# Masking four of the nine TensorE-masked key tiles on VectorE instead: a two-layer graph-attention kernel

## The chip, the cores and the metric

The kernel runs on one core of a Trainium2 chip. Its engines are TensorE (PE in the profile, PEld for its weight loads), VectorE (DVE), ScalarE (ACT), GpSimd (POOL) and SyncE (SP); each runs its own instruction stream and they meet through semaphores. The metric is the device time of one execution in microseconds (us).

## The reference

There are 4096 nodes with 512 features, and a dense 0/1 adjacency matrix `adj` of 4096 x 4096. Two graph-attention layers follow one another, each with a layer norm and a ReLU in front and a residual sum behind. The second one is the one that the change touches:

```python
h = jnp.maximum(_layernorm(x, axis=-1), 0.0)
keys, queries, values = ...                      # 8 heads of 64
atts = jnp.einsum('hqk,hmk->hqm', queries, keys) / key_dim ** 0.5
atts = atts - 1e+16 * (1.0 - adj)[None, :, :]    # the mask
atts = jax.nn.softmax(atts, axis=-1)
x = x + jnp.einsum('hqm,hmk,hko->qo', atts, values, Wo)
```

For every head and every query the scores against all 4096 keys are exponentiated, those without an edge are zeroed, and the rest is divided by its sum and multiplied with the values.

## The kernel before

The first layer and the projections of the second take the first 990 us. Behind them stands the attention of layer 2, and the change lies in it alone.

Attention runs over 8 blocks of 512 queries (`qb`), in each over 4 pairs of heads (`r`), and in each pair over 32 key tiles of 128 keys (`kt`). One tile of a pair is 128 keys x 2 heads x 512 queries, so each elementwise instruction on it is 128 partitions x 1024 floats. What happens to a tile depends on a table of tile numbers:

- A *shared* tile (23 of 32). TensorE makes the scores in PSUM (L1249: two heads, three half-precision products each). ScalarE takes the exponential in place (L674). VectorE multiplies it by the byte mask and writes it to one of four buffers `prob` in SBUF (L1060). From there TensorE multiplies it with the values (L1285), and GpSimd adds it to `pool_sum`, both inputs and the output in SBUF (L501; the first add of a pair, which takes two tiles at once, is L497).
- An *own* tile (9 of 32: `OWN`). TensorE adds four more matmuls that push the scores without an edge far below zero (`block_out`, L1263). ScalarE takes the exponential twice, once to SBUF as input of the values product (L673, `own_prob`, two buffers) and once in place in PSUM (L674). VectorE adds the copy in PSUM to its own sum `own_sum` in SBUF (L1010; the first of a pair is a scaling, L1007). The mask tile has to be inverted for it, once per block, by ScalarE (`flip`, L658), and the values of own tiles carry the factor 64 of the mask's bytes already.

So GpSimd and VectorE each hold a part of the softmax denominator. At tile 1 of the next pair VectorE joins them (`join`, L1017: it waits for the last GpSimd add, then adds `pool_sum` to `own_sum`), TensorE sums over the keys (L1294, behind tile 3), and VectorE inverts the result in four pieces behind tiles 6, 8, 10 and 13 (L1024), multiplies behind tile 14 (L1030) and makes the low half behind tile 17 (L1034). The first GpSimd add of a pair waits for the join of the pair before.

TensorE works in groups of two tiles, the order being written out in the code: scores of tiles a and a+1, `block_out` if a+1 is an own tile (own tiles are always the second of a group), then the values of tiles a-2 and a-1. There are three score buffers, so the scores of tile a+3 wait until VectorE is done with tile a. VectorE's mask of a shared tile waits until TensorE and GpSimd have both finished with the tile that had its `prob` buffer before, the fourth last shared one. In the first pair of each block but the first, four output products of the block before (L1269) stand between the tiles, each with an addition by VectorE (L1039).

Of the kernel before, what the change touches and what calls it, by code (L numbers as in the profile page):

```python
# [65 lines left out]
PB = 4  # L66
OB = 2

OWN = (5, 9, 11, 15, 17, 19, 25, 29, 31)
SHARED = [k for k in range(N // P) if k not in OWN]  # L70
BLOCKED = -2.0 ** 120
KB = 1024


def graph_layers(nc, x, adj, w0, a_dst, wk, wq, wv, wo, out):
    ctx = ExitStack()
    with ctx:
# [3 lines left out]
        def sem(name):  # L81
            return ctx.enter_context(nc.semaphore(name))
# [139 lines left out]
        mask_in = [sem(f"mask_in{c}") for c in range(CH)]  # L222
        s_ready, s_exp, p_masked, pv_done, den_done = (sem(n) for n in ("s_ready", "s_exp", "p_masked", "pv_done", "den_done"))
        divided, ot_high = sem("divided"), sem("ot_high")
        pool_added, sums_joined = sem("pool_added"), sem("sums_joined")
        o_copied, rden_done, ot_done, wo_done, out_ready = (sem(n) for n in ("o_copied", "rden_done", "ot_done", "wo_done", "out_ready"))
        xo_in = [sem(f"xo_in{b}") for b in range(2)]
# [4 lines left out]

        PRODUCTS = [(a, b, c) for c in range(FC) for a, b in ((0, 0), (0, 1), (1, 0))]
        STEPS = PAIRS * NT
        POOL_ADDS = len(SHARED) - 1

        def shared_place(k):

            return k // NT * len(SHARED) + SHARED.index(k % NT)
# [209 lines left out]
        @block.gpsimd  # L449
        def _(pool):  # L450
            nc.gpsimd.memset(identf[:, :], 0.0).then_inc(zeroed, 1)
            nc.gpsimd.memset(identb[:, :], 0.0).then_inc(zeroed, 1)
            nc.gpsimd.memset(onesf[:, :], 1.0).then_inc(consts_ready, 1)
            nc.gpsimd.memset(eps_c, EPS).then_inc(consts_ready, 1)
            nc.gpsimd.memset(esplit[:, :, 2, :], 0.0).then_inc(e_zero, 1)
            nc.gpsimd.memset(vscale[:, :], 1.0).then_inc(zeroed, 1)
            pool.wait_ge(zeroed, 3)
            for kt in OWN:
                nc.gpsimd.memset(vscale[:, kt:kt + 1], float(EDGE_BYTE)).then_inc(consts_ready, 1)
            for m in (identf, identb):  # L460
                nc.gpsimd.affine_select(out=m[:, :], in_=m[:, :], compare_op=ALU.not_equal, fill=1.0, base=0,
                                        pattern=[[-1, P]], channel_multiplier=1).then_inc(consts_ready, 1)

            pool.wait_ge(w_abs, 4)
            nc.gpsimd.partition_all_reduce(wmax_all, wmax, P, RMAX).then_inc(w_max, 1)
            for m in range(4):
                pool.wait_ge(w_hi, m + 1)
                nc.gpsimd.tensor_tensor(wsplit[:, m, 1, :], wf[:, m, :], wsplit[:, m, 0, :], ALU.subtract).then_inc(w_lo, 1)  # L470


            pool.wait_ge(ext_done, 3)
            nc.gpsimd.partition_all_reduce(ext_all[:, :], ext[:, :], P, RMAX).then_inc(ext_all_done, 1)


            pool.sem_inc(d_sq, 4)
            with pool.Fori(0, NB) as g:
                for idx in range(8):
                    pool.wait_ge(d_hi, g * 8 + idx + 1)  # L480
                    pool.wait_ge(d_nrm, g * 8 + idx + 1)
                    high = projected(g, idx, 0)
                    nc.gpsimd.tensor_tensor(sq[:, idx % 2, :], high, high, ALU.mult).then_inc(d_sq, 1)  # L483
            pool.wait_ge(d_nm2, 2)
            nc.gpsimd.partition_all_reduce(nm2_all, nm2, P, RMAX).then_inc(d_nm2_all, 1)


            pool.sem_inc(pool_added, POOL_ADDS)
            for qb in range(NB):
                for r in range(PAIRS):  # L490
                    pair = PAIRS * qb + r
                    for n in range(1, len(SHARED)):
                        k = r * NT + SHARED[n]
                        pool.wait_ge(p_masked, STEPS * (qb + 1) + k + 1)
                        if n == 1:
                            pool.wait_ge(sums_joined, pair + 1)
                            nc.gpsimd.tensor_tensor(pool_sum, prob[:, (shared_place(k) - 1) % PB, :, :],  # L497
                                                    prob[:, shared_place(k) % PB, :, :], ALU.add).then_inc(pool_added, 1)
                        else:
                            pool.wait_ge(pool_added, POOL_ADDS * (pair + 1) + n - 1)  # L500
                            nc.gpsimd.tensor_tensor(pool_sum, pool_sum, prob[:, shared_place(k) % PB, :, :], ALU.add).then_inc(pool_added, 1)  # L501
# [190 lines left out]
        def _(dve):  # L692
# [306 lines left out]
            dve.sem_inc(ot_done, 1)  # L999
            dve.sem_inc(sums_joined, 1)  # L1000

            def add_own(qb, k, sc):

                pair = PAIRS * qb + k // NT
                if k % NT == OWN[0]:
                    dve.wait_ge(den_done, pair + 1)
                    nc.vector.tensor_scalar(own_sum, sc, float(EDGE_BYTE), None, ALU.mult).then_inc(p_masked, 1)  # L1007
                else:
                    dve.wait_ge(p_masked, STEPS * (qb + 1) + own_tile(own_place(k) - 1) + 1)
                    nc.vector.scalar_tensor_tensor(out=own_sum, in0=sc, scalar=float(EDGE_BYTE), in1=own_sum,  # L1010
                                                   op0=ALU.mult, op1=ALU.add).then_inc(p_masked, 1)

# [29 lines left out]
            def masks(qb, first):  # L1042
                for at, (kind, k) in enumerate(ring):
# [8 lines left out]
                    if kt in OWN:  # L1052
                        add_own(qb, k, score[at % SB][:, :, :])
                    else:
                        place = shared_place(k)
                        used = shared_tile(place - PB)
                        if place >= PB or not first:
                            dve.wait_ge(pv_done, PB + STEPS * qb + used + 1)
                        dve.wait_ge(pool_added, POOL_ADDS * (PAIRS * qb + used // NT + 1) + max(SHARED.index(used % NT), 1))
                        nc.vector.tensor_tensor(prob[:, place % PB, :, :].rearrange("p h (t n) -> p h t n", t=TB),  # L1060
                                                score[at % SB][:, :, :].rearrange("p h (t n) -> p h t n", t=TB),
                                                mask[:, :, kt // 2, :, kt % 2].unsqueeze(1).broadcast_to([P, 2, TB, P]), ALU.mult).then_inc(p_masked, 1)
                    if r or not first:
                        done = (qb, r - 1) if r else (qb - 1, PAIRS - 1)
                        if kt == JOIN:
                            join(*done)
                        if kt in INVERT:
                            invert(*done, INVERT.index(kt))
                        if kt == DIVIDE:
                            divide(*done)  # L1070
                        if kt == LOW:
                            attention_low(*done)
# [296 lines left out]
```

## Time and profile before

| what | value |
|---|---|
| time, median of 3 runs | 2926.96 us (2923.38 to 2929.61) |
| the profiled execution: its time | 2931.93 us |
| the profiled execution: its span | 2930.1 us |
| busy share of the span: PE, DVE, ACT, POOL | 96%, 68%, 59%, 60% |
| tile masks on VectorE (L1060) | 736 of 1221 ns |
| own-tile additions on VectorE (L1010) | 256 of 1225 ns |
| additions on GpSimd (L501) | 672 of 2357 ns |

The busy shares are averages over the whole program; GpSimd does nearly nothing in the first third of it, so its 60% says little on the attention stage. The chain of waits is followed back from the last instruction and tells which engine's work set the end in each stretch. The rows for the attention stage stand in the section after the next.

### The profile page before, as it was taken

The numbers are of one execution on the slowest core, as the hardware profiler recorded it, in microseconds if no ns is written. First come the engines' busy times: TensorE is split into PE (matmuls) and PEld (weight loads), VectorE is DVE, ScalarE is ACT, GpSimd is POOL, SyncE is SP. The second block draws the span as 40 slices with busy tenths as digits, with TensorE's granted clock in tenths as the row PEclk, the third lists the DMA queues.
The fourth block names the chain that finished last, engine by engine and source line by source line (L and its number), as shares of the span: only waits on it lengthen the run. The fifth ranks groups of instructions, "written<-read, shape, count | busy, mean of one in ns | idle before, by whom it ended". The sixth has DMA issues, their size and how long they took to land.

```text
span 2930.1 us, 43327 instructions
## 1 busy us (share of the span) xinstructions
PE 2813.4 (96%) x16688; PEld 1034.0 (35%) x16704; DVE 1995.5 (68%) x2282; ACT 1722.6 (59%) x1672; POOL 1745.5 (60%) x796
## 2 busy tenths in 40 slices
PE   7876999998999899999999999999999999999997
PEld 3333444444444323333333333333333333333332
DVE  7885555543444477777777777776777776777775
ACT  2420000001232588878878878887887887887785
POOL 0200000000222488979979988997987997898885
PEclk9888999998999999999999999999999999999998
DMA  7239887762001100100010010010010001001000
GB/s 218 74 79 262 252 252 252 252 193 80 37 33 40 51 5 8 40 26 5 30 40 5 19 40 15 12 33 26 8 40 26 5 26 44 4 19 38 18 1 22
DMA packets 156046, 192.69 MB, mean 66 GB/s; under 512 B 90704, under 2 KB 107088, under 8 KB 154832
## 3 DMA queue, kind: packets, MB, share of 16 engines
q1 hardware_dynamic: 88272, 173.30, 17.3%
q10 hardware_dynamic: 67584, 16.79, 3.6%
q8 instruction: 128, 2.10, 0.3%
q14 instruction: 62, 0.51, 0.1%
HBM read 127.14 MB, written 46.14 MB: 59 GB/s over the span
## 4 chain that ended last, share of the span: by engine, by line
PE 70%; POOL 16%; DVE 5%; issue 5%; ACT 2%; DMA 1%; POOLq 0%; DVEq 0%; SPq 0%; ACTq 0%
PE bank L1285 20%; PE score L1249 16%; POOL work L501 16%; PE score L1133 15%; PE score L1213 6%; PE score L1263 4%; PE score L1201 3%; PE score L1269 3%; DVE work L1060 2%; ACT score L674 1%; PE bank L1294 1%; PE score L1115 1%; DMA work<-work 1%; DVE nodes L851 1%; DVE wide L855 1%
## 5 line engine op out<-in xcount | busy, mean ns | idle before, releaser
L501 POOL TENSOR_TENSOR work<-work 128x1024 f32<-128x1024 f32 x672 | 1584.0, 2357 | 186.4 <-DVE work L1060 102.9
L674 ACT ACTIVATE score<-score,small 128x1024 f32<-128x1024 f32 x1024 | 1183.1, 1175 | 309.9 <-PE score L1249 309.4
L1060 DVE TENSOR_TENSOR work<-score,wide 128x1024 f32<-128x1024 f32 x736 | 884.3, 1221 | 203.5 <-ACT score L674 173.2
L1249 PE MATMUL score<-wide 64*128 64x512 f16 x6144 | 763.3, 379 | 12.3 <-DVE work L1060 9.8
L1285 PE MATMUL bank<-work,nodes 128*64 128x512 f32 x2944 | 732.9, 602 | 0.0
L1133 PE MATMUL score<-wide,work 128*128 128x512 f16 x2048 | 473.8, 379 | 44.5 <-DVE work L911 26.7
L483 POOL TENSOR_TENSOR wide<-wide 128x512 bf16 (+1 forms) x64 | 66.4, 1039 | 742.8 <-issue 550.5
L1249 PEld LDWEIGHTS score<-wide 64*128 64x128 f16 x6144 | 253.7, 94 | 684.8 <-issue 257.7
L1010 DVE SCALAR_TENSOR_TENSOR work<-score,work 128x1024 f32<-128x1024 f32 x256 | 313.5, 1225 | 209.9 <-ACT score L674 208.9
L673 ACT ACTIVATE wide<-score,small 128x1024 f32<-128x1024 f32 x288 | 347.2, 1205 | 35.3 <-PE score L1263 31.6
L1285 PE MATMUL bank<-wide,nodes 128*64 128x512 f32 x1152 | 295.6, 592 | 0.0
L1285 PEld LDWEIGHTS bank<-work,nodes 128*64 128x64 f32 x2944 | 187.4, 136 | 277.3 <-issue 193.4
L603 ACT ACT_TABLE_LOAD x1 | 1.3, 1283 | 434.8 <-issue 434.8
L1133 PEld LDWEIGHTS score<-wide,work 128*128 128x128 fp8e4 x2048 | 125.4, 96 | 169.7 <-DVE work L911 27.0
L1213 PE MATMUL score<-wide,work 128*128 128x512 f16 x768 | 174.9, 381 | 5.0 <-POOL wide L483 4.2
L1263 PE MATMUL score<-wide,work 128*64 128x512 fp8e4 x1152 | 179.2, 391 | 0.0
L1134 PE MATMUL score<-work 128*128 128x24 f16 x1024 | 178.8, 175 | 0.0
L1134 PEld LDWEIGHTS score<-work 128*128 128x128 fp8e4 x1024 | 99.0, 97 | 124.8 <-issue 3.6
L1285 PEld LDWEIGHTS bank<-wide,nodes 128*64 128x64 f32 x1152 | 81.9, 137 | 162.1 <-issue 160.7
L1115 PE MATMUL score<-wide 128*128 128x512 f32 x256 | 123.6, 630 | 3.6 <-ACT nodes L541 3.6
L905 DVE TENSOR_REDUCE small<-score 128x8 f32<-128x24 f32 x32 | 5.8, 182 | 177.9 <-PE score L1134 177.9
L1024 DVE RECIPROCAL bank<-bank 128x128 f32<-128x128 f32 x128 | 121.9, 955 | 2.2 <-PE bank L1294 2.2
(109 smaller groups left out, 1638.9 us busy)
## 6 DMA issues: line engine op xcount, KB each, us to landing
work<-in_adj_dram SPq DMA_DIRECT2D x128, 512.0 KB, 6.8
adjt_dram<-work SPq DMA_DIRECT2D x32, 512.0 KB, 4.5
wide<-adjt_dram SPq DMA_DIRECT2D x32, 512.0 KB, 3.5
nodes<-in_x_dram SPq DMA_DIRECT2D x8, 1024.0 KB, 12.1
work<-in_x_dram SPq DMA_DIRECT2D x32, 256.0 KB, 4.2
x_dram<-nodes SPq DMA_DIRECT2D x32, 256.0 KB, 3.5
q_dram<-wide SPq DMA_DIRECT2D x32, 256.0 KB, 2.0
wide<-q_dram SPq DMA_DIRECT2D x32, 256.0 KB, 2.6
```

Source lines behind the costliest of these rows:

```text
L501: nc.gpsimd.tensor_tensor(pool_sum, pool_sum, prob[:, shared_place(k) % PB, :, :], ALU.add).then_inc(pool_added, 1)
L673: nc.scalar.activation(own_prob[place % OB], sc, ACT.Exp, bias=neg_shift, scale=alpha).then_inc(own_exp, 1)
L674: nc.scalar.activation(sc, sc, ACT.Exp, bias=neg_shift, scale=alpha).then_inc(s_exp, 1)
L1010: nc.vector.scalar_tensor_tensor(out=own_sum, in0=sc, scalar=float(EDGE_BYTE), in1=own_sum, op0=ALU.mult, op1=ALU.add).then_inc(p_masked, 1)
L1060: nc.vector.tensor_tensor(prob[:, place % PB, :, :].rearrange("p h (t n) -> p h t n", t=TB), score[at % SB][:, :, :].rearrange("p h (t n) ...
L1115: last = nc.tensor.matmul(bank[2 + j % 2], hta[:, j % 2, c, :], w0_sb[:, c, :], start=c == 0, stop=c == FC - 1)
L1133: nc.tensor.matmul(bank[u], w, emx_parts[:, k, s, :], start=first and s == 0, stop=last_k and s == parts - 1)
L1134: return nc.tensor.matmul(bank[2 + u][:, 0:3 * H], w, e_parts[:, k, :, :].rearrange("p s h -> p (s h)"), start=first, stop=last_k)
L1213: last = nc.tensor.matmul(bank[4 + idx % 2], w[:, ws, c, pair * P:(pair + 1) * P], htd[:, u, hs, c, :], start=n == 0, stop=n == len(PRODUC ...
L1249: last = nc.tensor.matmul(score[buf][:, e, :], keys[rows, ks, r, kt * P:(kt + 1) * P], qs[r][rows, s, :], start=n == 0, stop=n == 2 and kt ...
L1263: last = nc.tensor.matmul(score[buf][cols, e, :], blocker[:, cols], mask_float[:, :, kt // 2, :, kt % 2], start=False, stop=True)
L1285: last = nc.tensor.matmul(bank[6][e * HD:(e + 1) * HD, :], nodes[:, kt, (2 * r + e) * HD:(2 * r + e + 1) * HD], p[:, e, :], start=kt == 0, ...
```

## The change

Four of the nine own tiles of each pair, 9, 15, 19 and 29, become shared ones. Four shared tiles, 8, 14, 21 and 28, are no longer added by GpSimd: VectorE masks them like any shared tile and then adds the masked tile from `prob` to its `own_sum` by an instruction of its own. GpSimd adds 23 tiles of each pair in 22 instructions, as before. The sums on VectorE are made in the order of the tiles.

```diff
-OWN = (5, 9, 11, 15, 17, 19, 25, 29, 31)
+OWN = (5, 11, 17, 25, 31)
 SHARED = [k for k in range(N // P) if k not in OWN]
+
+DVE_SUMS = (8, 14, 21, 28)
+POOL_SUMS = [k for k in SHARED if k not in DVE_SUMS]
...
-        POOL_ADDS = len(SHARED) - 1
+        POOL_ADDS = len(POOL_SUMS) - 1
+        SUMS = sorted(OWN + DVE_SUMS)
...
-                    for n in range(1, len(SHARED)):
-                        k = r * NT + SHARED[n]
+                    for n in range(1, len(POOL_SUMS)):
+                        k = r * NT + POOL_SUMS[n]
...
+            def summed_before(qb, k):
+
+                other = SUMS[SUMS.index(k % NT) - 1]
+                if other in OWN:
+                    dve.wait_ge(p_masked, STEPS * (qb + 1) + k // NT * NT + other + 1)
+                else:
+                    dve.wait_ge(dve_added, len(DVE_SUMS) * PAIRS * qb + dve_place(k // NT * NT + other) + 1)
+
+            def add_shared(qb, k):
+
+                dve.wait_ge(p_masked, STEPS * (qb + 1) + k + 1)
+                summed_before(qb, k)
+                nc.vector.tensor_tensor(own_sum, own_sum, prob[:, shared_place(k) % PB, :, :], ALU.add).then_inc(dve_added, 1)
...
-                    dve.wait_ge(p_masked, STEPS * (qb + 1) + own_tile(own_place(k) - 1) + 1)
+                    summed_before(qb, k)
...
-                        dve.wait_ge(pool_added, POOL_ADDS * (PAIRS * qb + used // NT + 1) + max(SHARED.index(used % NT), 1))
+                        if used % NT in POOL_SUMS:
+                            dve.wait_ge(pool_added, POOL_ADDS * (PAIRS * qb + used // NT + 1) + max(POOL_SUMS.index(used % NT), 1))
+                        else:
+                            dve.wait_ge(dve_added, len(DVE_SUMS) * PAIRS * qb + dve_place(used) + 1)
                         nc.vector.tensor_tensor(prob[:, place % PB, :, :].rearrange("p h (t n) -> p h t n", t=TB),
                                                 score[at % SB][:, :, :].rearrange("p h (t n) -> p h t n", t=TB),
                                                 mask[:, :, kt // 2, :, kt % 2].unsqueeze(1).broadcast_to([P, 2, TB, P]), ALU.mult).then_inc(p_masked, 1)
+                        if kt in DVE_SUMS:
+                            add_shared(qb, k)
```

On VectorE, before, from tile 7 to tile 15 of the second pair of the first block (L1060 masks a tile, L1010 adds an own tile, L1024 is an inversion piece, L1030 the division):

```order
L1060 TENSOR_TENSOR work<-score,wide 128x1024 x2
L1024 RECIPROCAL bank<-bank 128x128
L1010 SCALAR_TENSOR_TENSOR work<-score,work 128x1024
L1060 TENSOR_TENSOR work<-score,wide 128x1024
L1024 RECIPROCAL bank<-bank 128x128
L1010 SCALAR_TENSOR_TENSOR work<-score,work 128x1024
L1060 TENSOR_TENSOR work<-score,wide 128x1024 x2
L1024 RECIPROCAL bank<-bank 128x128
L1060 TENSOR_TENSOR work<-score,wide 128x1024
L1030 TENSOR_TENSOR bank<-work,bank 128x512
L1010 SCALAR_TENSOR_TENSOR work<-score,work 128x1024
```

The same stretch after the change (line numbers are 22 to 25 higher: L1085 masks, L1022 is the new addition, L1032 adds an own tile, L1046 inverts, L1052 divides), to the masks of tiles 15 and 16:

```order
L1085 TENSOR_TENSOR work<-score,wide 128x1024 x2
L1022 TENSOR_TENSOR work<-work 128x1024
L1046 RECIPROCAL bank<-bank 128x128
L1085 TENSOR_TENSOR work<-score,wide 128x1024 x2
L1046 RECIPROCAL bank<-bank 128x128
L1032 SCALAR_TENSOR_TENSOR work<-score,work 128x1024
L1085 TENSOR_TENSOR work<-score,wide 128x1024 x2
L1046 RECIPROCAL bank<-bank 128x128
L1085 TENSOR_TENSOR work<-score,wide 128x1024
L1022 TENSOR_TENSOR work<-work 128x1024
L1052 TENSOR_TENSOR bank<-work,bank 128x512
L1085 TENSOR_TENSOR work<-score,wide 128x1024 x2
```

The additions of own tiles 9 and 15 have become masks, and a new instruction stands behind the masks of tiles 8 and 14, ahead of an inversion piece and of the division, each of which stands ahead of the next tile's mask.

On TensorE, before, the groups of tiles 6 to 11 of the same pair (L1249 scores of two tiles, L1263 `block_out`, L1285 values, two rows where one of the two tiles is read from `own_prob`, which lies in `wide`):

```order
L1249 MATMUL score<-wide 128x512 x12
L1285 MATMUL bank<-work,nodes 64x512 x2
L1285 MATMUL bank<-wide,nodes 64x512 x2
L1249 MATMUL score<-wide 128x512 x12
L1263 MATMUL score<-wide,work 64x512 x4
L1285 MATMUL bank<-work,nodes 64x512 x4
L1249 MATMUL score<-wide 128x512 x12
L1263 MATMUL score<-wide,work 64x512 x4
L1285 MATMUL bank<-work,nodes 64x512 x2
L1285 MATMUL bank<-wide,nodes 64x512 x2
```

And after it (L1276 scores, L1290 `block_out`, L1312 values):

```order
L1276 MATMUL score<-wide 128x512 x12
L1312 MATMUL bank<-work,nodes 64x512 x2
L1312 MATMUL bank<-wide,nodes 64x512 x2
L1276 MATMUL score<-wide 128x512 x12
L1312 MATMUL bank<-work,nodes 64x512 x4
L1276 MATMUL score<-wide 128x512 x12
L1290 MATMUL score<-wide,work 64x512 x4
L1312 MATMUL bank<-work,nodes 64x512 x4
```

The four `block_out` matmuls of tile 9 are gone, and the values of tile 9 read `prob`, which VectorE writes, where they read `own_prob`, which ScalarE wrote. On ScalarE the second exponential of the four tiles and their `flip` go.

## Rows read from the trace of the kernel before

**Rows 1.** The page: busy shares, and the chain's shares by engine.

```profile
PE 2813.4 (96%) x16688; PEld 1034.0 (35%) x16704; DVE 1995.5 (68%) x2282; ACT 1722.6 (59%) x1672; POOL 1745.5 (60%) x796
...
PE 70%; POOL 16%; DVE 5%; issue 5%; ACT 2%; DMA 1%; POOLq 0%; DVEq 0%; SPq 0%; ACTq 0%
```

**Rows 2.** Busy time in a stretch of the attention stage; the last three: clock, DMA share, GB/s.

```profile
1000.00:2000.00 1000.00, 996.92 (x6209) 315.09 (x6208) 745.95 (x663) 819.13 (x764) 871.18 (x370) 1.00 0.07 22
```

**Rows 3.** GpSimd in order of time: start, length, instructions, [idle before <- releaser].

```profile
1467.87 2.35 POOL L497 TENSOR_TENSOR work<-work 128x1024 f32<-128x1024 f32 x1 [1.47 <-DVE work L1017]
...
1506.39 4.86 POOL L501 TENSOR_TENSOR work<-work 128x1024 f32<-128x1024 f32 x2 [2.96 <-DVE work L1060]
...
1536.13 2.36 POOL L497 TENSOR_TENSOR work<-work 128x1024 f32<-128x1024 f32 x1 [3.40 <-DVE work L1017]
1538.63 27.36 POOL L501 TENSOR_TENSOR work<-work 128x1024 f32<-128x1024 f32 x11
1566.39 2.35 POOL L501 TENSOR_TENSOR work<-work 128x1024 f32<-128x1024 f32 x1 [0.41 <-DVE work L1060]
1569.32 22.36 POOL L501 TENSOR_TENSOR work<-work 128x1024 f32<-128x1024 f32 x9 [0.57 <-DVE work L1060]
1593.15 2.36 POOL L497 TENSOR_TENSOR work<-work 128x1024 f32<-128x1024 f32 x1 [1.47 <-DVE work L1017]
```

**Rows 4.** The chain of waits in order of time: start, length, what.

```profile
1553.13 1.87 PE bank L1285 x8
1555.00 1.40 PE score L1249 x12
1556.40 0.55 PE score L1263 x4
1556.95 1.72 PE bank L1285 x8
...
1566.01 0.77 PE score L1249 x6
```

**Rows 5.** VectorE in order of time, the end of the last pair.

```profile
2903.38 1.23 DVE L1017 TENSOR_TENSOR work<-work 128x1024 f32<-128x1024 f32 x1 [3.36 <-POOL work L501]
```

**Rows 6.** The page's groups: busy, mean ns of one | idle before, releaser.

```profile
L501 POOL TENSOR_TENSOR work<-work 128x1024 f32<-128x1024 f32 x672 | 1584.0, 2357 | 186.4 <-DVE work L1060 102.9
L1060 DVE TENSOR_TENSOR work<-score,wide 128x1024 f32<-128x1024 f32 x736 | 884.3, 1221 | 203.5 <-ACT score L674 173.2
L1010 DVE SCALAR_TENSOR_TENSOR work<-score,work 128x1024 f32<-128x1024 f32 x256 | 313.5, 1225 | 209.9 <-ACT score L674 208.9
L673 ACT ACTIVATE wide<-score,small 128x1024 f32<-128x1024 f32 x288 | 347.2, 1205 | 35.3 <-PE score L1263 31.6
```

**Rows 7.** The groups of the attention stage by line.

```profile
L1017 DVE TENSOR_TENSOR work<-work 128x1024 f32<-128x1024 f32 x30 | 36.7, 1223 | 10.3 <-POOL work L501 9.5
```

**Rows 8.** GpSimd in order of time, in the first layer.

```profile
98.29 4.08 POOL L470 TENSOR_TENSOR wide<-wide 128x2048 f16<-128x2048 f32 x1 [10.73 <-ACT wide L538]
105.99 4.07 POOL L470 TENSOR_TENSOR wide<-wide 128x2048 f16<-128x2048 f32 x1 [3.62 <-ACT wide L538]
```

**Rows 9.** VectorE in order of time, in the same stretch.

```profile
98.82 4.09 DVE L733 TENSOR_TENSOR wide<-nodes,wide 128x512 f32<-128x512 f32 x1
...
107.09 3.51 DVE L733 TENSOR_TENSOR wide<-nodes,wide 128x512 f32<-128x512 f32 x1
```

**Rows 10.** All of line L733: shortest, median, longest in ns, starts, form.

```profile
L733 DVE TENSOR_TENSOR wide<-nodes,wide x32: 676/691/4493, 24.2 to 166.2; 128x512 f32<-128x512 f32 x32
```

**Rows 11.** All engines in order of time, tiles 7 to 14 of a pair.

```profile
1602.16 2.49 DVE L1060 TENSOR_TENSOR work<-score,wide 128x1024 f32<-128x1024 f32 x2
...
1604.57 0.95 DVE L1024 RECIPROCAL bank<-bank 128x128 f32<-128x128 f32 x1
...
1605.02 1.47 PE L1249 MATMUL score<-wide 64*128 64x512 f16 x12
...
1611.96 1.47 PE L1249 MATMUL score<-wide 64*128 64x512 f16 x12
...
1614.03 1.23 DVE L1060 TENSOR_TENSOR work<-score,wide 128x1024 f32<-128x1024 f32 x1
```

More of the change, by code:

```diff
@@ L224, in graph_layers @@
         divided, ot_high = sem("divided"), sem("ot_high")
+        dve_added = sem("dve_added")
         pool_added, sums_joined = sem("pool_added"), sem("sums_joined")
@@ L496, in _ @@
                             pool.wait_ge(sums_joined, pair + 1)
-                            nc.gpsimd.tensor_tensor(pool_sum, prob[:, (shared_place(k) - 1) % PB, :, :],
+                            nc.gpsimd.tensor_tensor(pool_sum, prob[:, shared_place(r * NT + POOL_SUMS[0]) % PB, :, :],
                                                     prob[:, shared_place(k) % PB, :, :], ALU.add).then_inc(pool_added, 1)
@@ L1000, in _, with dve_place @@
             dve.sem_inc(sums_joined, 1)
+            def dve_place(k):
+                return k // NT * len(DVE_SUMS) + DVE_SUMS.index(k % NT)
+            def summed_before(qb, k):
[8 more added lines that the diff above has]
+                nc.vector.tensor_tensor(own_sum, own_sum, prob[:, shared_place(k) % PB, :, :], ALU.add).then_inc(dve_added, 1)
             def add_own(qb, k, sc):
```

## The prediction

> **What bounds the kernel now.** I read the page's busy shares and its chain of waits first, then the attention stage by a stretch of it, then GpSimd in order of time, and last the places where VectorE and GpSimd touch the same memory. TensorE looks like the bound: 96% busy, and 70% of the chain; but GpSimd holds 16% of it, with 60% busy [rows 1]. In the attention stage alone GpSimd is busy 871 of 1000 us, more than VectorE (746) and ScalarE (819) [rows 2]. The order of time shows why. A pair without output products starts every 57.02 us (1536.13 to 1593.15), and in it GpSimd adds nearly without a break [rows 3]. Eleven adds take 27.36 us, so from start to start one takes (27.36 - 2.36) / 10 = 2.50 us, 2.36 of work and 0.14 between. Then come 0.41 and 0.57 us of idleness, 0.27 and 0.43 above that 0.14: GpSimd was short of a masked tile for 0.70 us in all. At the end 1.47 us pass before the next pair's first add, during the join. 21 x 2.50 + 2.36 + 1.47 = 56.33 us, plus 0.70, is the pair. The chain follows it: TensorE's groups up to the scores of tile 20, then GpSimd to the join [rows 3, 4]. So TensorE has the first two thirds of a pair, by 0.70 us, and GpSimd would set it at 56.33 us if TensorE were any faster. In a pair with output products (68.26 us, 1467.87 to 1536.13) GpSimd waits for tiles, up to 2.96 us at once, and TensorE is the bound [rows 3]. There are 32 pairs: 7 with output products, the very first, and 24 that GpSimd shares, the last one among them, since its join waits 3.36 us for GpSimd [rows 5].
>
> **What TensorE gains.** A group of two shared tiles costs 1.87 + 1.40 = 3.27 us, one with `block_out` 1.40 + 0.55 + 1.72 = 3.67 [rows 4]: 0.40 us for each of the four tiles, 1.60 us a pair. In the 24 pairs only 0.70 of it can be had, then GpSimd's 56.33 stands. ScalarE's 1.2 us less per tile [rows 6] lie beside other work, as do the inversions of mask tiles that go.
>
> **What VectorE pays.** An own tile's addition (1225 ns) becomes a mask (1221 ns): nothing [rows 6]. The four new additions are the cost. By length one would be 1.22 us, as the join, which has the same two inputs in SBUF [rows 7]; but the join runs while GpSimd waits for it. VectorE's masks and own-tile additions, with one input in PSUM, keep 1.22 us while GpSimd adds [rows 6]. What happens to a VectorE addition with two SBUF inputs beside a GpSimd instruction is seen in the first layer. L733 takes 691 ns as a rule and 4493 at most [rows 10]. One began at 98.82, 0.53 us into a GpSimd subtraction that ran from 98.29 to 102.37, and ended at 102.91, 0.54 behind it; another began at 107.09 and ended at 110.60, 0.54 behind GpSimd's end at 110.06 [rows 8, 9]. So it stood until GpSimd was through, and then its 512 elements took 0.54 us. The new additions have 1024: 1.08 us behind the end of the add that GpSimd is at.
>
> Does GpSimd stand in its turn while VectorE adds? No row shows GpSimd coming second. The bounds are 0 and the 1.08 us less the 0.14 for which GpSimd pauses anyway: 0.94 us an addition. I take 0.94: what these rows show is one of the two keeping the other out for a whole instruction, and I see no reason why this should be one-sided. VectorE, waiting already, gets in during the 0.14.
>
> The Trainium skill (SBUF — State Buffer, section "Who interferes with whom") says that a VectorE instruction with two SBUF inputs and a GpSimd instruction that reads SBUF compete for one read interface, and that the order of issue decides which of them blocks. The rows above agree for VectorE coming second (4.09 instead of 0.69 us); for GpSimd coming second no row here speaks, and by that rule the sum below stands, while without it that of the rival in which GpSimd is not held would.
>
> **Two places in a pair,** with the pair from 1593.15 on. GpSimd's fifth add runs from 1593.15 + 4 x 2.50 = 1603.15 to 1605.51. Mask 8 ends at 1602.16 + 2.49 = 1604.65 [rows 11], so the addition of tile 8 stands until 1605.51 and ends at 1606.59; GpSimd's sixth add, due at 1605.65, starts at 1606.59. Queued behind it on VectorE are the inversion piece (1604.57 before [rows 11], now about 1606.5) and mask 9, 0.86 us later, done at 1608.6. GpSimd wants tile 9 as its seventh add, at 1603.15 + 5.00 + 0.94 = 1609.1: in time. TensorE wants it earlier. The next group began at 1605.02 before [rows 11], now 0.40 sooner, 1604.62, and the values of tile 9 are due 1.40 + 0.55 + 0.86 later, at 1607.4: TensorE waits 1.2 us.
>
> At tile 14 it is a matter of phase. The values of tile 9 start at 1608.65 and take 0.95, the group from 1609.6 takes 3.27, so the scores of tile 14 start at 1612.87. Before, mask 14 started 2.07 us behind them (1614.03 against 1611.96 [rows 11]), so now it runs from 1614.94 to 1616.2. GpSimd's ninth add runs, 0.94 late, from 1614.09 to 1616.45, and its tenth is due at 1616.59. The addition of tile 14 is thus there 0.25 us before the ninth ends and 0.4 us before the tenth starts: it gets in between and ends at 1617.5. The division and mask 15 follow to 1619.2; GpSimd wants tile 15 at 1620.0, and TensorE waits for it 0.3 us. Behind tiles 21 and 28 an addition may stand up to 2.36 us, but GpSimd has masked tiles in hand there, and loses its 0.94 each.
>
> **The sum.** In each of the 24 pairs -0.70 + 4 x 0.94 = +3.06 us, 73 us. In the 7 output pairs TensorE gains 1.60 and waits 1.2 + 0.3, and behind tile 20 an output product covers each addition: nothing. The first pair and the end: nothing. The profiled execution took 2931.93 us; with 73 it would be 3005. It is 5 us above the median of the runs, so I predict 3000 us.
>
> **Rivals.**
> The addition of tile 14 misses the gap. Then it stands until the tenth add ends at 1618.95, ends at 1620.0, mask 15 at 1621.85, and GpSimd starves 1.85 us more in each of the 24 pairs, TensorE in the seven output pairs about 2.6: 44 + 18 us more, 3062. For it speaks how narrow 0.4 us is; against it that all durations here repeat to some hundredths.
> GpSimd is not held. Then 56.33 stays, and the additions only wait. Mask 9 is about 0.5 late for GpSimd's 1608.15, and the addition of tile 14 falls right on the start of the tenth add, so tile 15 is late by up to 2.75: between -0.2 and +2.55 us a pair, -5 to +61, about 2955 in the middle. Against it is that nothing in the rows makes the standing one-sided.
> The other side: no standing at all, each addition 1.22 us wherever it falls. Then mask 9 is done at 1608.0 and mask 15 some 0.5 us late for GpSimd: -0.70 + 0.5 in the 24 pairs, -1.60 + 0.6 + 0.4 in the 7, -9 us together, 2918, and -30 at best if nothing is late. It decides if the new line's mean is under 1.3 us while GpSimd works; the two long L733 speak against it.
> More than one addition finds no tile in hand behind it: above 3070.
>
> **How the numbers follow.** The forecast has 0.50 (its own range 2988 to 3018), tile 14 late 0.22, GpSimd not held 0.15, no standing 0.06, worse 0.07. Leaving out the last, the no-standing case and the lower half of the third, 0.2 together, the range is 2965 to 3072. About 0.2% (6 us) is what a measurement of this kernel can tell from no change. Faster by more has the no-standing case's 0.05 and a corner of the third, 0.06; within it 0.03; slower 0.91.
>
> **What would show it.** The new line on VectorE with 1.2 to 3.4 us where GpSimd works, each ending about 1.08 us behind the end of a GpSimd add, and the next GpSimd add 0.94 us late. First adds of pairs without output products about 60.1 us apart (62 if tile 14 misses the gap, 56 to 59 if GpSimd isn't held); those with output products still about 68.3. TensorE waiting for VectorE before the values of tiles 9 and 15. I am wrong if the new line has a flat 1.22 us, or if the pairs with outputs grow as much as the others.

## The result and the profile after

The changed kernel takes 3018.5 us (median of four runs, 3017.4 to 3020.4) against 2926.8: a ratio of 1.031, interval 1.030 to 1.033. It is slower, by 92 us. The forecast was 3000 us in a range of 2965 to 3072, with 2988 to 3018 for the case that it was worked out for.

From the page of the changed kernel: busy shares, the chain's shares by engine, and groups (busy, mean ns of one | idle before, releaser). L506 is GpSimd's add (L501 before), L1085 the mask (L1060), L1022 the new addition, L1032 an own tile's (L1010), L1312 the values (L1285).

```profile
PE 2789.7 (92%) x16176; PEld 997.2 (33%) x16192; DVE 2242.3 (74%) x2410; ACT 1566.2 (52%) x1512; POOL 1828.0 (61%) x792
...
POOL 41%; PE 11%; issue 6%; DVE 6%; ACT 1%; POOLq 0%; DMA 0%; DVEq 0%; SPq 0%
...
L506 POOL TENSOR_TENSOR work<-work 128x1024 f32<-128x1024 f32 x672 | 1666.6, 2480 | 197.3 <-DVE work L1085 107.0
...
L1085 DVE TENSOR_TENSOR work<-score,wide 128x1024 f32<-128x1024 f32 x864 | 1028.8, 1217 | 193.9 <-ACT score L679 171.6
L1312 PE MATMUL bank<-work,nodes 128*64 128x512 f32 x3456 | 872.5, 608 | 85.2 <-DVE work L1085 85.1
...
L1022 DVE TENSOR_TENSOR work<-work 128x1024 f32<-128x1024 f32 x128 | 274.9, 2147 | 4.4
...
L1032 DVE SCALAR_TENSOR_TENSOR work<-score,work 128x1024 f32<-128x1024 f32 x128 | 155.6, 1216 | 67.1 <-ACT score L679 67.1
```

The chain has gone over to GpSimd. Its shares here can't be held against those of [rows 1], as this one could be followed back only to 1037 us of the span and that one to its start; from 1040 us to the end GpSimd holds 62% of it and TensorE 17%, where before it was 25 and 67%. A new addition takes 2147 ns in the mean, not the 1223 of the join with the same operands [rows 7]. Masks and own-tile additions, with one input in PSUM, are as long as before [rows 6]. GpSimd's adds are the same instructions on the same shapes and take 123 ns more in the mean, and TensorE, which never waited ahead of its values matmuls, waits there for VectorE's masks.

GpSimd in a pair without output products, order of time: start, length, instruction, [idle before].

```profile
1371.90 2.35 POOL L502 TENSOR_TENSOR work<-work 128x1024 f32<-128x1024 f32 x1 [1.47 <-DVE work L1039]
...
1384.39 3.15 POOL L506 TENSOR_TENSOR work<-work 128x1024 f32<-128x1024 f32 x1
...
1395.18 3.26 POOL L506 TENSOR_TENSOR work<-work 128x1024 f32<-128x1024 f32 x1
...
1408.57 3.14 POOL L506 TENSOR_TENSOR work<-work 128x1024 f32<-128x1024 f32 x1
...
1421.84 3.15 POOL L506 TENSOR_TENSOR work<-work 128x1024 f32<-128x1024 f32 x1
...
1431.46 2.35 POOL L502 TENSOR_TENSOR work<-work 128x1024 f32<-128x1024 f32 x1 [1.47 <-DVE work L1039]
```

VectorE in the same pair, the mask of tile 8 and the four additions:

```profile
1382.18 1.23 DVE L1085 TENSOR_TENSOR work<-score,wide 128x1024 f32<-128x1024 f32 x1
1383.44 1.90 DVE L1022 TENSOR_TENSOR work<-work 128x1024 f32<-128x1024 f32 x1
...
1394.99 1.23 DVE L1022 TENSOR_TENSOR work<-work 128x1024 f32<-128x1024 f32 x1
...
1406.75 2.76 DVE L1022 TENSOR_TENSOR work<-work 128x1024 f32<-128x1024 f32 x1
...
1420.33 2.46 DVE L1022 TENSOR_TENSOR work<-work 128x1024 f32<-128x1024 f32 x1
```

The three additions that stood end 1.08 to 1.09 us behind the end of the GpSimd add that was running (the add before the one at 1384.39 ended 0.14 earlier, at 1384.25; 1383.44 + 1.90 = 1385.34); the one at 1394.99 came just before the running add ended, got in at the pause ahead of 1395.18 and took no longer than an addition by itself. The next GpSimd add has its row begin on time, 0.14 us behind its predecessor, and last 3.14 to 3.26 instead of 2.36 us. So the hold of GpSimd lies inside its row: 0.79 us, and 0.90 where VectorE came in just before it. The pair is 59.56 us long, and that is the 56.33 worked out from [rows 3] plus 0.79 + 0.90 + 0.78 + 0.79 = 59.59. There is no other loss in it: GpSimd is never short of a tile.

A pair with output products, GpSimd:

```profile
1491.03 2.36 POOL L502 TENSOR_TENSOR work<-work 128x1024 f32<-128x1024 f32 x1 [1.47 <-DVE work L1039]
...
1514.34 2.35 POOL L506 TENSOR_TENSOR work<-work 128x1024 f32<-128x1024 f32 x1
...
1519.59 2.36 POOL L506 TENSOR_TENSOR work<-work 128x1024 f32<-128x1024 f32 x1 [2.89 <-DVE work L1085]
...
1561.88 2.36 POOL L502 TENSOR_TENSOR work<-work 128x1024 f32<-128x1024 f32 x1 [3.31 <-DVE work L1039]
```

VectorE there, mask and addition of tile 14:

```profile
1513.23 1.21 DVE L1085 TENSOR_TENSOR work<-score,wide 128x1024 f32<-128x1024 f32 x1
1514.47 3.30 DVE L1022 TENSOR_TENSOR work<-work 128x1024 f32<-128x1024 f32 x1
```

And TensorE, the values of tile 15:

```profile
1519.56 0.65 PE L1312 MATMUL bank<-work,nodes 128*64 128x512 f32 x2 [2.60 <-DVE work L1085]
```

Here the addition of tile 14 comes at 1514.47, 0.13 us after GpSimd's tenth add has started, and stands for the whole of it. Mask 15 is late, TensorE stands 2.60 us and GpSimd 2.89. Such a pair now takes 70.85 us in the trace where it took 68.26; in three of the seven it is about 72.4, of which more below.

What makes this pair different is not an output product, as they stand behind tile 20. A pair with output products is also the first pair of its block, in which ScalarE inverts mask tiles (`flip`, L663). That of tile 17 stands ahead of the exponential of tile 13, and VectorE's mask of tile 13 waits for it:

```profile
1509.51 0.62 ACT L663 ACTIVATE wide<-wide 128x512 uint8<-128x512 uint8 x1
1510.03 1.17 ACT L679 ACTIVATE score<-score,small 128x1024 f32<-128x1024 f32 x1
```

```profile
1511.23 1.23 DVE L1085 TENSOR_TENSOR work<-score,wide 128x1024 f32<-128x1024 f32 x1 [0.39 <-ACT score L679]
```

In the pair shown before, mask 13 has no such wait. Counted from the first GpSimd add, the addition of tile 14 comes after 23.44 us here (1514.47 - 1491.03) and after 23.09 there (1394.99 - 1371.90): 0.35 us decide whether it gets in ahead of the tenth add. No run leaves the inversion out, so that it is the cause is read from the trace alone; that the phase decides is tested below.

The bill in the spans, 2930.1 to 3018.6 us, from the starts of GpSimd's first adds: the 23 intervals without output products 57.05 to 59.65 in the mean, 60 us; the last pair and what follows 2.5; the seven with output products 68.25 to 71.56 in the mean, 23; the first pair 60.95 to 67.05, 6; and the first add of all comes 3 us earlier. Together 88.5.

### The profile page after: what moved, and what is told of

It is laid out like the page before. It is cut to its first block, busy times and chain, and to the rows that moved or that the text cites. A ratio compares the mean times of both kernels' runs of the same rounds, so it can differ in the third digit from the quotient of the medians.

```text
span 3018.6 us, 42235 instructions
## 1 busy us (share of the span) xinstructions
PE 2789.7 (92%) x16176; PEld 997.2 (33%) x16192; DVE 2242.3 (74%) x2410; ACT 1566.2 (52%) x1512; POOL 1828.0 (61%) x792
## 4 chain that ended last, share of the span: by engine, by line
POOL 41%; PE 11%; issue 6%; DVE 6%; ACT 1%; POOLq 0%; DMA 0%; DVEq 0%; SPq 0%
POOL work L506 38%; PE bank L1312 5%; DVE work L1085 4%; PE score L1276 4%; PE score L1296 3%; POOL work L502 2%; DVE work L1039 1%; ACT score L679 1%; ACT wide L678 0%; PE score L1290 0%; POOLq L505 0%; DVE bank L1046 0%; PE bank L1321 0%; DVEq L1082 0%; DVE work L1032 0%
## 5 line engine op out<-in xcount | busy, mean ns | idle before, releaser
L506 POOL TENSOR_TENSOR work<-work 128x1024 f32<-128x1024 f32 x672 | 1666.6, 2480 | 197.3 <-DVE work L1085 107.0
L1085 DVE TENSOR_TENSOR work<-score,wide 128x1024 f32<-128x1024 f32 x864 | 1028.8, 1217 | 193.9 <-ACT score L679 171.6
L1312 PE MATMUL bank<-work,nodes 128*64 128x512 f32 x3456 | 872.5, 608 | 85.2 <-DVE work L1085 85.1
L1276 PE MATMUL score<-wide 64*128 64x512 f16 x6144 | 769.3, 380 | 41.1 <-DVE work L1085 40.8
L1276 PEld LDWEIGHTS score<-wide 64*128 64x128 f16 x6144 | 252.2, 94 | 720.4 <-issue 394.0
L1312 PEld LDWEIGHTS bank<-work,nodes 128*64 128x64 f32 x3456 | 206.3, 136 | 492.9 <-DVE work L1085 223.7
L1022 DVE TENSOR_TENSOR work<-work 128x1024 f32<-128x1024 f32 x128 | 274.9, 2147 | 4.4
L678 ACT ACTIVATE wide<-score,small 128x1024 f32<-128x1024 f32 x160 | 192.8, 1205 | 42.2 <-PE score L1290 40.4
L1032 DVE SCALAR_TENSOR_TENSOR work<-score,work 128x1024 f32<-128x1024 f32 x128 | 155.6, 1216 | 67.1 <-ACT score L679 67.1
L1312 PE MATMUL bank<-wide,nodes 128*64 128x512 f32 x640 | 164.5, 592 | 0.0
L974 DVE TENSOR_TENSOR wide<-score,wide 128x512 f16<-128x512 f32 (+1 forms) x64 | 44.3, 692 | 116.9 <-ACT wide L637 116.9
L1046 DVE RECIPROCAL bank<-bank 128x128 f32<-128x128 f32 x128 | 121.6, 952 | 2.2 <-PE bank L1321 2.2
```

The costliest lines, as they stand in the source:

```text
L678: nc.scalar.activation(own_prob[place % OB], sc, ACT.Exp, bias=neg_shift, scale=alpha).then_inc(own_exp, 1)
L1022: nc.vector.tensor_tensor(own_sum, own_sum, prob[:, shared_place(k) % PB, :, :], ALU.add).then_inc(dve_added, 1)
L1276: last = nc.tensor.matmul(score[buf][:, e, :], keys[rows, ks, r, kt * P:(kt + 1) * P], qs[r][rows, s, :], start=n == 0, stop=n == 2 and kt ...
L1312: last = nc.tensor.matmul(bank[6][e * HD:(e + 1) * HD, :], nodes[:, kt, (2 * r + e) * HD:(2 * r + e + 1) * HD], p[:, e, :], start=kt == 0, ...
```

## The experiments

Theory A is the prediction's: a VectorE addition with both inputs in SBUF and a GpSimd add keep each other out, and whether an addition stands for a whole GpSimd add is a matter of tenths. Against it stand others: late values, VectorE's queue as such, other places. In the texts below "hold" is GpSimd's 0.8 to 0.9 us. The diffs are against the changed kernel and show the lines that carry the change; `...` stands for others.

**Leaving the additions out.** The waits for these additions go with them.

```diff
...
-                        if kt in DVE_SUMS:
-                            add_shared(qb, k)
...
```

> The changed kernel with the four new VectorE additions left out (the denominators then lack four tiles; the first own tile's scaling adds 1.0 so that no sum is zero). Theory A, the additions and GpSimd keep each other out: GpSimd is back at 56.3 to 56.5 us for a pair without output products, pairs with them fall to about 66.7, and the whole to 2890 to 2910 us. Theory B, it is the masks of the four tiles that are late because their values come from VectorE instead of ScalarE: most of the loss stays, above 2970 us.

2902.6 us, 0.991 of the kernel before (0.990 to 0.993). The two kinds of pair, GpSimd's first adds:

```profile
1402.39 2.35 POOL L502 TENSOR_TENSOR work<-work 128x1024 f32<-128x1024 f32 x1 [1.47 <-DVE work L1039]
1458.73 2.35 POOL L502 TENSOR_TENSOR work<-work 128x1024 f32<-128x1024 f32 x1 [1.47 <-DVE work L1039]
1525.45 2.36 POOL L502 TENSOR_TENSOR work<-work 128x1024 f32<-128x1024 f32 x1 [3.40 <-DVE work L1039]
```

56.34 and 66.72 us: GpSimd's floor as read off [rows 3], and TensorE's 68.26 less 1.54, nearly the whole 1.60. So the masks and the values that come from VectorE cost next to nothing; taking the `block_out`s away is worth 25 us, and the additions cost 116. Theory B falls.

**One input in PSUM.** TensorE also has to wait for the addition before it writes that score buffer again.

```diff
...
-                nc.vector.tensor_tensor(own_sum, own_sum, prob[:, shared_place(k) % PB, :, :], ALU.add).then_inc(dve_added, 1)
+                nc.vector.tensor_tensor(own_sum, sc, own_sum, ALU.add).then_inc(dve_added, 1)
...
```

> The changed kernel with the new addition reading the unmasked exponentials in PSUM in place of the masked tile in SBUF (the denominators are not those of the reference), so that it has one input in SBUF; TensorE's wait for that score buffer also waits for the addition. Theory A: every addition 1.22 us, every GpSimd add 2.36, pairs without output products 56.4 to 57.5 us, the whole 2905 to 2940 us. Theory C, VectorE's longer queue as such costs the time, wherever the operands lie: pairs near 59 us, the whole above 2980 us.

2947.1 us, 1.007 (1.006 to 1.009): 71 us less than the changed kernel, with the same number of instructions. Groups of the attention stage:

```profile
L506 POOL TENSOR_TENSOR work<-work 128x1024 f32<-128x1024 f32 x628 | 1480.2, 2357 | 189.5 <-DVE work L1085 115.9 <-POOL work L506 2.2 <-POOL work L502 0.4
...
L1276 PE MATMUL score<-wide 64*128 64x512 f16 x5736 | 721.7, 378 | 56.2 <-DVE work L1022 55.3 <-DVE work L1085 0.7 <-DVE work L1032 0.2
L1022 DVE TENSOR_TENSOR work<-score,work 128x1024 f32<-128x1024 f32 x120 | 146.9, 1225 | 4.1
```

The addition is 1225 ns and GpSimd's add 2357, both as if the other were not there. It came out 7 us above the expected span all the same: pairs without output products take 57.54 us in the mean, 1.1 over those without additions, and TensorE stands 55 us for the additions, whose score buffer it now has to wait for. So an addition that collides with nothing was not free here; how much of that is its length and how much the wait that the edit adds, this run doesn't tell.

**One tile later.**

```diff
-                        if kt in DVE_SUMS:
-                            add_shared(qb, k)
+                    if kt - 1 in DVE_SUMS:
+                        add_shared(qb, k - 1)
```

> The changed kernel with each new addition issued behind the next tile's mask instead of ahead of it. Theory A: GpSimd is held just as often, so pairs without output products stay at 59.4 to 59.7 us; but mask 15 no longer stands behind the addition of tile 14, so the pairs with output products fall from 70.8 to 72.4 to 68 to 69 and TensorE's clock stays up in them: 2985 to 3003 us. Theory C: the place of the addition in VectorE's queue is what costs, so pairs without output products fall to about 57 us as well, and the whole to about 2935 us.

2997.6 us, 1.024 (1.022 to 1.025). First adds of a pair of each kind:

```profile
1421.19 2.35 POOL L502 TENSOR_TENSOR work<-work 128x1024 f32<-128x1024 f32 x1 [1.47 <-DVE work L1039]
1480.96 2.35 POOL L502 TENSOR_TENSOR work<-work 128x1024 f32<-128x1024 f32 x1 [1.47 <-DVE work L1039]
1549.54 2.36 POOL L502 TENSOR_TENSOR work<-work 128x1024 f32<-128x1024 f32 x1 [2.60 <-DVE work L1039]
```

59.77 and 68.58 us: in the first GpSimd is held four times as before; in the second the loss is gone. The place in the queue decides the output pairs, the hold the others; theory C's 57 us for the first kind did not come.

**Without the addition of tile 14.**

```diff
-                            add_shared(qb, k)
+                            if kt == 14:
+                                dve.sem_inc(dve_added, 1)
+                            else:
+                                add_shared(qb, k)
```

> The changed kernel with the addition of tile 14 alone left out (the denominators lack that tile). Theory A: pairs without output products lose one hold of GpSimd, 0.9 us, to 58.7 us; pairs with output products lose TensorE's 2.6 us wait before the values of tile 15 and the lower clock that followed it in three of seven, to 68.2 to 68.6 us; the whole 2963 to 2980 us. Theory D, the loss in the output pairs comes from the additions of tiles 8, 21 and 28: those pairs stay above 70 us, the whole near 2995 us.

2971.7 us, 1.016 (1.014 to 1.017):

```profile
1414.45 2.35 POOL L502 TENSOR_TENSOR work<-work 128x1024 f32<-128x1024 f32 x1 [1.47 <-DVE work L1039]
1473.20 2.36 POOL L502 TENSOR_TENSOR work<-work 128x1024 f32<-128x1024 f32 x1 [1.48 <-DVE work L1039]
1541.28 2.36 POOL L502 TENSOR_TENSOR work<-work 128x1024 f32<-128x1024 f32 x1 [3.30 <-DVE work L1039]
```

58.75 and 68.08 us: one hold less in the pairs without output products, and the output pairs' whole loss with this one addition. Theory D falls.

**Shifting the phase, both ways.** Two kernels move one inversion piece on VectorE, and with it the addition of tile 14 by some tenths.

```diff
-        JOIN, SUM_UP, INVERT, DIVIDE, HIGH, LOW = 1, 3, (6, 8, 10, 13), 14, 16, 17
+        JOIN, SUM_UP, INVERT, DIVIDE, HIGH, LOW = 1, 3, (6, 8, 10, 12), 14, 16, 17
```

> The changed kernel with the fourth inversion piece on VectorE behind mask 12 instead of behind mask 13, so that mask 14 and the addition of tile 14 come some 0.4 us earlier. Theory A, with the phase of tile 14 deciding: in the output pairs the addition now comes before GpSimd's tenth add starts instead of 0.13 us after it, and stands under 0.5 us; these pairs fall to 68.0 to 68.6 us, the others stay at 59.6, the whole 2993 to 3003 us. Theory D, the output pairs' loss does not hang on that phase: unchanged, 3015 to 3022 us.

The other way:

```diff
-        JOIN, SUM_UP, INVERT, DIVIDE, HIGH, LOW = 1, 3, (6, 8, 10, 13), 14, 16, 17
+        JOIN, SUM_UP, INVERT, DIVIDE, HIGH, LOW = 1, 3, (6, 8, 12, 13), 14, 16, 17
```

> The changed kernel with the third inversion piece on VectorE behind mask 12 instead of behind mask 10 (the fourth stays behind 13), so that mask 14 comes some 0.4 us later. Theory A: now the addition of tile 14 misses the gap in the pairs without output products too, stands for all of GpSimd's tenth add, and GpSimd starves for tile 15: 61.2 to 62 us a pair instead of 59.6, the whole 3055 to 3080 us. Theory D: unchanged, 3015 to 3022 us.

The first: 2993.1 us, 1.023 (1.022 to 1.025). VectorE's addition of tile 14 in an output pair:

```profile
1503.43 1.23 DVE L1022 TENSOR_TENSOR work<-work 128x1024 f32<-128x1024 f32 x1
```

GpSimd's tenth add there, between the first add of the pair and that of the next:

```profile
1480.34 2.35 POOL L502 TENSOR_TENSOR work<-work 128x1024 f32<-128x1024 f32 x1 [1.47 <-DVE work L1039]
1503.64 3.24 POOL L506 TENSOR_TENSOR work<-work 128x1024 f32<-128x1024 f32 x1
1548.75 2.36 POOL L502 TENSOR_TENSOR work<-work 128x1024 f32<-128x1024 f32 x1 [3.32 <-DVE work L1039]
```

Now VectorE comes 0.21 us before the tenth add, takes 1.23, and GpSimd's row is the one that is long; the pair takes 68.41. Of the 28 us that this kernel's span is shorter than the changed one's (2990.6 against 3018.6), the seven output pairs are 22; 6.5 are the first pair, to which we come back. The second: 3061.9 us, 1.046 (1.044 to 1.047). VectorE's addition of tile 14 in a pair without output products:

```profile
1399.20 2.93 DVE L1022 TENSOR_TENSOR work<-work 128x1024 f32<-128x1024 f32 x1
```

GpSimd's first, tenth and eleventh add there, and the first of the next pair:

```profile
1375.39 2.36 POOL L502 TENSOR_TENSOR work<-work 128x1024 f32<-128x1024 f32 x1 [1.47 <-DVE work L1039]
1398.70 2.35 POOL L506 TENSOR_TENSOR work<-work 128x1024 f32<-128x1024 f32 x1
1403.94 2.36 POOL L506 TENSOR_TENSOR work<-work 128x1024 f32<-128x1024 f32 x1 [2.89 <-DVE work L1085]
1436.88 2.36 POOL L502 TENSOR_TENSOR work<-work 128x1024 f32<-128x1024 f32 x1 [1.47 <-DVE work L1039]
```

VectorE comes 0.50 us after the tenth add, stands 2.93, GpSimd starves 2.89 for tile 15, and the pair takes 61.49 us. The prediction's first rival, 3062 us, is this kernel.

**Where GpSimd has slack.** Nine own tiles as before the change, but the four additions on VectorE, so that GpSimd has 18 adds.

```diff
-OWN = (5, 11, 17, 25, 31)
+OWN = (5, 9, 11, 15, 17, 19, 25, 29, 31)
```

> All nine own tiles as before the change, but tiles 8, 14, 21 and 28 added by VectorE: GpSimd has 18 adds a pair instead of 22, so it has some 10 us of slack. Theory A: holding GpSimd then costs nothing, and the tiles behind tiles 8, 14 and 28 are own ones whose values don't wait for VectorE, so TensorE sets the pair at 56.8 to 57.8 us, output pairs at 68 to 69, the whole 2925 to 2955 us. Theory C, four additions are simply too much for VectorE's queue: pairs at 59 us or more, the whole above 2975 us.

2989.4 us, 1.021 (1.020 to 1.023): a clear miss for theory A, with pairs of 59.14 us in the mean where 56.8 to 57.8 was expected, and what theory C had put (59 us or more). VectorE, the additions of tiles 8 and 14 of one pair:

```profile
1431.72 1.50 DVE L1022 TENSOR_TENSOR work<-work 128x1024 f32<-128x1024 f32 x1
...
1442.61 2.85 DVE L1022 TENSOR_TENSOR work<-work 128x1024 f32<-128x1024 f32 x1
```

The scores matmuls on TensorE in the attention stage, with the idle time ahead of them:

```profile
L1276 PE MATMUL score<-wide 64*128 64x512 f16 x5590 | 700.6, 378 | 52.1 <-DVE work L1085 27.7 <-DVE work L1032 24.3
```

With no hold that matters, TensorE stands for VectorE's buffers. Two more kernels split this. Both have the nine own tiles; the first has the additions left out, the second has them reading PSUM.

```diff
-OWN = (5, 11, 17, 25, 31)
+OWN = (5, 9, 11, 15, 17, 19, 25, 29, 31)
...
-                        if kt in DVE_SUMS:
-                            add_shared(qb, k)
...
```

> Nine own tiles, tiles 8, 14, 21 and 28 masked and added by nobody (the denominators lack them; 1.0 is added so that no sum is zero). All theories: TensorE alone sets the pair, at 56.8 us (16 groups of 3.27, nine block_outs of 0.40, 0.86 for the denominators), output pairs at 67.6 to 68.2, the whole 2918 to 2925 us. It is the floor from which the four additions of nine_own (pairs of 59.1 us) are counted.

```diff
-OWN = (5, 11, 17, 25, 31)
+OWN = (5, 9, 11, 15, 17, 19, 25, 29, 31)
...
-                nc.vector.tensor_tensor(own_sum, own_sum, prob[:, shared_place(k) % PB, :, :], ALU.add).then_inc(dve_added, 1)
+                nc.vector.tensor_tensor(own_sum, sc, own_sum, ALU.add).then_inc(dve_added, 1)
...
```

> As nine_own, with the addition reading the unmasked exponentials in PSUM instead of the masked tile in SBUF (the denominators are not those of the reference), and TensorE's wait for that score buffer waiting for it too. GpSimd has slack in both. Theory E, the 2.3 us a pair that nine_own has above the floor come from VectorE's standing while GpSimd adds: most of them go, pairs of 57.0 to 57.8 us, the whole 2928 to 2945 us. Theory F, they come from the additions' own 1.22 us in a stretch (tiles 7 to 16) where VectorE has no idle time: pairs at 58.3 us or more, the whole 2965 us or more.

Without the additions 2916.2 us, 0.996 (0.995 to 0.998), 2 us under what was expected, with pairs of 56.77; with one input in PSUM 2958.9 us, 1.011 (1.009 to 1.012), and pairs of 57.94, between what theories E and F had. So of the 2.37 us a pair that the additions cost in the kernel with nine own tiles, 1.17 are in the kernel without collisions too, from the additions' own length and the buffer wait that came with the edit. As the colliding kernel hasn't that wait, VectorE's standing is worth at least the other 1.20. Neither theory E nor F has it alone, and the two parts of the 1.17 are not separated.

**Looking for a better version.** Eight own tiles (19 is a shared one) and two tiles added by VectorE; then nine own tiles with tile 24 alone added by VectorE; each against the changed kernel:

```diff
-OWN = (5, 11, 17, 25, 31)
+OWN = (5, 9, 11, 15, 17, 25, 29, 31)
...
-DVE_SUMS = (8, 14, 21, 28)
+DVE_SUMS = (21, 28)
```

> Own tiles 5, 9, 11, 15, 17, 25, 29, 31 (19 becomes a shared one), tiles 21 and 28 added by VectorE, 22 tiles by GpSimd in 21 adds. Theory A: GpSimd's floor is 56.33 less 2.50 and plus two holds of 0.79, 55.4 us; TensorE's is 0.40 under its 56.8; so TensorE sets the pair at 56.4 to 57.0 us and the output pairs at 67.8 to 68.5: 2908 to 2927 us, at or below the kernel before. Theory C: two additions still cost more than they save, 2935 us or more.

```diff
-OWN = (5, 11, 17, 25, 31)
+OWN = (5, 9, 11, 15, 17, 19, 25, 29, 31)
...
-DVE_SUMS = (8, 14, 21, 28)
+DVE_SUMS = (24,)
```

> Nine own tiles, tile 24 alone added by VectorE, GpSimd 22 tiles in 21 adds. GpSimd's floor falls to 56.33 less 2.50 plus 0.79, 54.6 us; tile 24 lies in a stretch where VectorE idles, ahead of an own tile. If nothing waits, TensorE's 56.8 us set the pair, 0.2 to 0.3 under the kernel before, and the whole is 2918 to 2925 us; if the addition's standing holds up TensorE, 2930 us or more.

2935.4 us, 1.003 (1.002 to 1.004), pairs of 57.38 us; and 2925.9 us, 1.000 (0.999 to 1.001), pairs of 56.97. The first misses theory A's 2908 to 2927 and is at the lower edge of what its theory C expected; the second falls between its two expectations and cannot be told from the kernel before. No version that computes the same result beats it.

## Why the prediction was right and where it was wrong

- The bound was read rightly: GpSimd at 56.33 us a pair right under TensorE. The kernel without additions shows 56.34, and pairs of its kind gain 0.63 us in the mean there, with 0.70 put.
- The standing of VectorE was right, and its size: an addition that stands ends 1.08 to 1.09 us behind GpSimd's add (1.08 was put).
- That GpSimd is held in its turn was an assumption, and right. Its size was put at 0.94 us and is 0.79, or 0.90 where VectorE comes in at the pause, just before GpSimd's next add; four of them are 3.26 instead of 3.76. With it the 24 pairs cost about 62 us instead of 73. The Trainium skill (SBUF — State Buffer, section "Who interferes with whom") has it that the order of issue decides who blocks; the trace agrees in both directions, with 3.30 us on VectorE at 1514.47 and 3.26 on GpSimd at 1395.18.
- In the pairs without output products, tile 14 came out as worked out: the addition starts 0.19 us before GpSimd's tenth add (0.4 was put), and these pairs take 59.6 us (60.1 was put). TensorE's waits before the values of tiles 9 and 15 were put at 1.2 and 0.3 us; in the pair shown they are 1.13 and 0.20.
- The step that failed is "In the 7 output pairs TensorE gains 1.60 and waits 1.2 + 0.3 [...]: nothing". They cost 3.3 us each, 23 in all, more than the 2.6 of the others, and that they grow as much as the others was the prediction's own sign of being wrong. The 0.3 us had been worked out in a pair without output products and carried over. In an output pair the first rival happens: the addition misses the gap by 0.13 us, TensorE waits 2.60 us before the values of tile 15, and the pair grows by the 2.6 us of that rival (68.25 to 70.85); three pairs lose 1.6 more with TensorE's clock, which no case had. The prediction took one phase for all pairs. It has ScalarE's inversions of mask tiles beside other work and speaks only of those that go; by the trace, one that remains in the first pair of a block makes tile 14 later by 0.35 us. Moving one inversion piece of VectorE by a tile showed, in both directions, that the phase decides.
- "The first pair [...]: nothing" failed as well: 6 us. Without the additions that pair takes 59.07 us, with them one tile later 59.92, with them ahead of the next mask 67.05: each of its four additions takes 2.6 to 3.4 us there, and GpSimd then starves 2.3. But it hangs on the phase in which the pair begins. The kernel with the fourth piece behind tile 12 runs the same instructions in it, as no inversion falls into the first pair, and took 60.51; its additions took 2.01 us at most. So the 6 us are what one execution showed, not a fixed price. GpSimd's first adds of that pair and the next in that kernel:

```profile
993.20 2.35 POOL L502 TENSOR_TENSOR work<-work 128x1024 f32<-128x1024 f32 x1 [7.51 <-DVE work L1085]
...
1053.71 2.36 POOL L502 TENSOR_TENSOR work<-work 128x1024 f32<-128x1024 f32 x1 [2.20 <-DVE work L1039]
```

- The total is nearer than its terms, and that is luck: 11 us put too high in the 24 pairs stand against 23 and 6 put at nothing. 3018.5 lies just above 2988 to 3018; the whole range holds it because the rival of tile 14 was in it.
- The prediction has GpSimd's time as what an addition costs in most pairs. The kernels with nine own tiles show a cost on TensorE as well: where GpSimd has slack, the four additions still cost 2.37 us a pair.

## What to carry to other kernels

Before a sum is given to VectorE, ask for each operand whether it lies in SBUF or in PSUM, and whether GpSimd is reading SBUF at the time: the own tiles' additions of this kernel are free of collisions because one of their inputs is in PSUM. A cost worked out from one engine's phase against another's holds for the pairs whose phase it is; where the margin is a few tenths of a microsecond, work it out for each kind of pair, or give both outcomes. And count for an added instruction what it holds up on both engines, not its length alone.

## What the hardware showed beside that

A held GpSimd instruction doesn't show as idle time: its row starts on time and is longer, 3.15 instead of 2.36 us, so its busy share rises (1828 us against 1746 [rows 1]) with no work added.

In three of the seven output pairs TensorE's clock fell after its 2.60 us wait. Two stretches of the changed kernel, each 1.4 to 1.9 us behind such a wait, in output pairs of 72.43 and 70.85 us; the last three columns are granted clock, DMA share and GB/s:

```profile
1270.00:1275.00 5.00, 5.00 (x26) 1.36 (x23) 4.05 (x4) 2.49 (x3) 4.63 (x3) 0.76 0.00 0
1521.00:1526.00 5.00, 5.00 (x31) 1.69 (x28) 4.17 (x5) 3.74 (x5) 4.43 (x3) 1.00 0.01 2
```

The mean of 0.76 is a part of the stretch at 1.2 GHz and the rest at 2.4; behind the other wait the clock stayed up. It cost 1.6 us a pair, 5 us in all, and in the kernels without that wait no output pair lost its clock. But the wait alone doesn't do it: the kernel with the third piece behind tile 12 has one of 2.46 to 2.48 us in all seven output pairs and lost its clock in none of them. Why three and not seven stays open.
